# Second attention of a two-layer transformer kernel: queries and keys in four 32-row bands

## What was changed

In the second attention the rows of queries (`x = 0`) and keys (`x = 1`) lie in one tile, `KM[:, o, x]`, each head in a band of 32 partitions of its own: 24 rows of terms and 2 rows for the maxima, which are ones on the key side, set once. Another permutation of the weights (`PERM1`) orders the features. The parts go to DRAM already repeated for the six terms and come back in four transfers, one for each band; the masked copies on VectorE are gone. Each matmul of scores or maxima now takes 26 or 24 rows of one band instead of 128 or 96; `score_pair` issues one of the scores and one of the maxima in turn, of bands that are two apart. A bank `CS` now holds both key halves of one head, and the exponential writes them to two buffers. The distribution of the 32 units over the slots is as before.

```diff
-C_TRI, C_REG, C_CAP, C_IOTA = 1286, 1350, 1358, 1366
+C_TRI, C_REG, C_CAP, C_PERM1, C_IOTA = 1286, 1350, 1358, 1366, 1494
+R1, A1 = 24, 2
...
+    c[16 * (i % 8) + 4 * (i // 8 % 4) + i // 32, C_PERM1 + i] = 1
...
+        def rows1(o, x, j, n):
+            return KM[32 * j:32 * j + n, o, x, :, :]
...
+        parts1 = nc.dram_tensor("parts1", [BUFS, 20, P, T], BF16, kind="Internal").ap()
...
-        e_pout, e_qs, e_ku = event("e_pout", 3, by=16), event("e_qs", 6, by=16), event("e_ku", 3, by=16)
-        e_km = event("e_km", 2, 4)
+        e_pout, e_qs, e_ku = event("e_pout", 3, 5, 16), event("e_qs", 6, 0, 16), event("e_ku", 3, 0, 16)
+        e_km, e_kq, s_aug = event("e_km", 2, 0), event("e_kq", 0, 4, 16), sem("s_aug")
...
-                        sp.dma_start(QS[ROWS:ROWS + 2 * J, ph, :, :].rearrange("p c t -> p (c t)"),
-                                     max_dram[ph, 0:n, :].rearrange("(r c) t -> r (c t)", c=NC8)
-                                     ).then_inc(e_min.sem, 16)
+                        if L == 0:
+                            sp.dma_start(QS[ROWS:ROWS + 2 * J, ph, :, :].rearrange("p c t -> p (c t)"),
+                                         max_dram[ph, 0:n, :].rearrange("(r c) t -> r (c t)", c=NC8)
+                                         ).then_inc(e_min.sem, 16)
+                        else:
+                            for a in range(2):
+                                sp.dma_start(KM[R1 + a:P:32, ph, 0, :, :].rearrange("p c t -> p (c t)"),
+                                             max_dram[ph, 32 * a:32 * a + 32, :].rearrange("(r c) t -> r (c t)", c=NC8)
+                                             ).then_inc(e_min.sem, 16)
...
                         wait(sp, e_split, L, b)
+                        if L:
+                            parts_in(b, o)
+                            return
...
+                def parts_in(b, o):
+
+                    wait(sp, e_kq, L, b - 3, own=w_sp)
+                    two = [PARTS[:, k, :].rearrange("p (x t) -> p x t", x=2) for k in range(3)]
+                    for x, s in ((0, slice(0, 3)), (1, slice(10, 13))):
+                        sp.dma_start(parts1[o, s].rearrange("s p t -> p s t"),
+                                     two[0][:, x, :].unsqueeze(1).to_broadcast([P, 3, T])).then_inc(e_pout.sem, 16)
+                    for x, s in ((0, slice(3, 6, 2)), (1, slice(8, 14, 5))):
+                        sp.dma_start(parts1[o, s].rearrange("s p t -> p s t"),
+                                     two[1][:, x, :].unsqueeze(1).to_broadcast([P, 2, T])).then_inc(e_pout.sem, 16)
+                    sp.dma_start(parts1[o, 4:10:5].rearrange("s p t -> p s t"), two[2]).then_inc(e_pout.sem, 16)
+                    wait(sp, e_pout, L, b, own=w_sp)
+                    wait(sp, e_cmm, L, b - 3)
+                    wait(sp, e_amm, L, b - 3, own=w_sp)
+                    src = parts1[o, 0:16].rearrange("(x s) p t -> x s p t", x=2)[:, 0:6].rearrange(
+                        "x s (d j c) t -> j (s d) x (c t)", d=4, j=4)
+                    for j in range(4):
+                        sp.dma_start(KM[32 * j:32 * j + R1, o, 0:2, :, :].rearrange("p x c t -> p x (c t)"), src[j]
+                                     ).then_inc(e_kq.sem, 16)
...
                 if L:
                     load_gb(0)
+                    sp.wait_ge(s_aug, 3)
                 steps(sp, step)
...
+                        if L:
+                            nc.scalar.activation(PT[:, 2 * G % 4:2 * G % 4 + 2, m * T:m * T + T],
+                                                 CS[n % 3][:, :].rearrange("p (k t) -> p k t", k=2), ACT.Exp
+                                                 ).then_inc(e_exp.sem, 1)
+                            continue
...
-            for k, m in enumerate([PERM, PERM, IDF, IDF, PERM, PERM, IDF, IDF]):
+            for k, m in enumerate([PERM, PERM, IDF, IDF, PERM1, PERM1, IDF, IDF]):
...
-                    if L == 1:
-                        q, c, j = u // 16, u // 2 % 8, 2 * (u % 2)
-                        mm(bank[:, :].rearrange("p (j t) -> p j t", j=2), QS[0:ROWS, o, c, q * P:q * P + P],
-                           KM[0:ROWS, o, j:j + 2, c, :], start=True, stop=True).then_inc(e_amm.sem, 1)
...
+                def score_pair(b, o, G, g, u):
+
+                    n = 4 * (G or 0) + g
+                    if u is not None:
+                        wait(pe, e_amax, L, b + 1, max(u - 2, 0))
+                        c, j, o1 = u // 4, (u + 2) % 4, (o + 1) % 3
+                    if G is not None:
+                        wait(pe, e_exp, L, b, max(n - 2, 0))
+                    for h in range(2):
+                        if G is not None:
+                            x = mm(CS[n % 3][:, T * h:T * h + T], rows1(o, 1, g, R1 + A1)[:, G, P * h:P * h + P],
+                                   rows1(o, 0, g, R1 + A1)[:, G, :], start=True, stop=True)
+                            if h:
+                                x.then_inc(e_cmm.sem, 1)
+                        if u is not None:
+                            y = mm(AB[u % 3][:, T * h:T * h + T], rows1(o1, 0, j, R1)[:, c, P * h:P * h + P],
+                                   rows1(o1, 1, j, R1)[:, c, :], start=True, stop=True)
+                            if h:
+                                y.then_inc(e_amm.sem, 1)
...
-                    wait(pe, e_exp, L, b, n * G + 2 if kb == 0 else n * (G + 1))
+                    wait(pe, e_exp, L, b, n * G + 2 if kb == 0 and L == 0 else n * (G + 1))
...
+                        if s == 0 and s2 and L:
+                            wait(pe, e_kq, L, i + 1)
...
+                        if L:
+                            for k in range(2):
+                                if G is not None or units:
+                                    score_pair(i, ph, G, k, units.pop(0) if units else None)
...
                         if s4 and s < GROUPS[L] // 4:
...
+                        if L:
+                            for k in range(2, 4):
+                                if G is not None or units:
+                                    score_pair(i, ph, G, k, units.pop(0) if units else None)
...
-                    if s1 and (s, k) in (((9, 2), (9, 3)) if L == 0 else ((7, 3), (8, 1), (8, 3), (9, 0))):
+                    if s1 and L == 0 and (s, k) in ((9, 2), (9, 3)):
...
-                        dst = MXv[:, u // 16, u // 2 % 8, 2 * (u % 2):2 * (u % 2) + 2]
+                        dst = MXv[:, :, u // 4, (u + 2) % 4]
...
+            dve.wait_ge(f_yo, TILES0)
+            for o in range(BUFS):
+                v.memset(KM[:, o, 1, :, :], 1.0).then_inc(s_aug, 1)
```

More of the change, by code:

```diff
@@ L253, in build @@
         e_nm, e_nmT, e_mts = event("e_nm", 3), event("e_nmT"), event("e_mts")
-        e_mout, e_min = event("e_mout", by=16), event("e_min", by=16)
+        e_mout, e_min = event("e_mout", by=16), event("e_min", 1, 2, 16)
         e_cmm, e_exp = event("e_cmm", 12, 32), event("e_exp", 12, 32)
@@ L291, in build @@
         PERM, ROT = CON[:, C_PERM:C_PERM + P], CON[:, C_ROT:C_ROT + P]
+        PERM1 = CON[:, C_PERM1:C_PERM1 + P]
         WRAW = KM[:, 0, :, :, :].rearrange("p a b c -> p (a b c)").bitcast(F32)
@@ L820, in max_unit @@
                     wait(pe, e_amax, L, b, max(u - 2, 0))
-                    if L == 1:
-                        q, c, j = u // 16, u // 2 % 8, 2 * (u % 2)
-                        mm(bank[:, :].rearrange("p (j t) -> p j t", j=2), QS[0:ROWS, o, c, q * P:q * P + P],
-                           KM[0:ROWS, o, j:j + 2, c, :], start=True, stop=True).then_inc(e_amm.sem, 1)
-                    elif u < 4:
+                    if u < 4:
                         for h in range(2):
@@ L844, in scores @@
                     for g, (c, j) in enumerate(heads(L, G)[g0:g1]):
[L845 to L851, removed]
+                        mm(CS[n % 3][:, g * w:g * w + w], KM[:, o, j, c, kb * P:kb * P + P],
+                           QS[:, o, c, T - w:T], start=(g == 0), stop=False, skip_group_check=True)
+                    v = CS[n % 3][:, :].rearrange("p (g t) -> p g t", t=w)
+                    mm(v[:, :, 0:P], IDB[:, :], MCB[:, 0:g1 - g0, :],
+                       start=False, stop=True, skip_group_check=True).then_inc(e_cmm.sem, 1)
                 def values(b, o, G, kb):
                     n = len(banks(L))
-                    wait(pe, e_exp, L, b, n * G + 2 if kb == 0 else n * (G + 1))
+                    wait(pe, e_exp, L, b, n * G + 2 if kb == 0 and L == 0 else n * (G + 1))
                     if G % 2 == 0 and kb == 0:
@@ L896, in step @@
                         units = list(chunk(L, s)) if s2 else []
-                        if s == 0 and s2:
+                        if s == 0 and s2 and L:
+                            wait(pe, e_kq, L, i + 1)
+                        elif s == 0 and s2:
                             wait(pe, e_qs, L, i + 1)
@@ L902, in step @@
                             wait(pe, e_v, L, i)
-                        if units:
```

(23 more changed lines are left out.)

## What the kernel has to compute

```python
q = jnp.einsum('bte,fe->btf', query, Wq).reshape(Bsz, Tt, 2 * H, hd).transpose(0, 2, 1, 3)
k = jnp.einsum('bse,fe->bsf', query, Wk).reshape(Bsz, Tt, 2 * H, hd).transpose(0, 2, 1, 3)
v = jnp.einsum('bse,fe->bsf', query, Wv).reshape(Bsz, Tt, H, 2 * hd).transpose(0, 2, 1, 3)
q = q * scaling
scores = jnp.einsum('bhtd,bhsd->bhts', q, k)
attn_w = jax.nn.softmax(scores.astype(jnp.float32), axis=-1).astype(q.dtype)
...
aw = aw[:, :, 0] - lam * aw[:, :, 1]
attn = jnp.einsum('bhts,bhsd->bhtd', aw, v)
```

## Baseline

| | before |
|---|---|
| time, median of 3 runs | 2707.37 us (2706.62 to 2708.53) |
| profiled execution, its own time | 2707.1 us |
| its span | 2705.2 us |
| PE (TensorE matmul) busy | 1989.1 us (74%) |
| PEld (TensorE weight load) busy | 1267.6 us (47%) |
| DVE (VectorE) busy | 1722.7 us (64%) |
| ACT (ScalarE) busy | 1364.4 us (50%) |
| POOL (GpSimd) busy | 1269.4 us (47%) |
| mean granted clock of TensorE | 0.89 |

### Its profile

How to read it: one execution, slowest core, us unless ns; L and a number is a source line. 1 busy time by engine, 2 the same in 40 slices (tenths; PEclk the granted TensorE clock), 3 DMA queues, 4 the chain that set the end, 5 groups by cost and what they waited for, 6 DMA issues and landing times.

```text
span 2705.2 us, 62436 instructions
## 1 busy us (share of the span) xinstructions
PE 1989.1 (74%) x16390; PEld 1267.6 (47%) x16391; DVE 1722.7 (64%) x4608; ACT 1364.4 (50%) x2969; POOL 1269.4 (47%) x1712
## 2 busy tenths in 40 slices
PE   3677777777777639997688778888788888888420
PEld 2445454545454439996244444444444444444320
DVE  3566666666666532221788888888888888885223
ACT  1345454545444414443476666666676666776110
POOL 1144444444444431112256556665566656665235
PEclk6788889989888969998799999999999999999675
DMA  8122222222222122221221122212222122220344
GB/s 238 48 67 65 70 64 70 64 70 60 75 59 75 43 61 72 70 70 49 67 58 51 49 60 59 61 47 51 63 59 57 46 57 61 58 55 15 91 119 99
DMA packets 181387, 180.78 MB, mean 67 GB/s; under 512 B 31570, under 2 KB 151522, under 8 KB 181104
## 3 DMA queue, kind: packets, MB, share of 16 engines
q1 hardware_dynamic: 168816, 153.18, 20.5%
q0 software_dynamic: 12288, 24.42, 3.4%
HBM read 115.85 MB, written 62.42 MB: 66 GB/s over the span
## 4 chain that ended last, share of the span: by engine, by line
PE 34%; issue 20%; DVE 12%; POOL 10%; ACT 9%; DMA 7%; SPq 2%; ACTq 1%; DVEq 1%; POOLq 1%
PE OB L862 5%; PE CS L845 5%; PE CS L1034 5%; PE AB L823 4%; PE AB L1022 3%; ACT PT L709 3%; POOL xs L1695 2%; DMA GY<-ys,GI 2%; DVE MX L1347 2%; DMA parts_dram<-PARTS 1%; POOL RSTD L1577 1%; ACT PARTS L691 1%; POOL QK L1648 1%; POOL RES L1651 1%; DVE KM L1329 1%
## 5 line engine op out<-in xcount | busy, mean ns | idle before, releaser
L1347 DVE TENSOR_REDUCE MX<-AB 128x2 f32<-128x512 f32 (+1 forms) x1408 | 931.2, 681 | 311.8 <-PE AB L823 152.3
L709 ACT ACTIVATE PT<-CS 128x512 f32<-128x512 f32 x1408 | 758.9, 600 | 167.3 <-PE CS L845 127.2
L845 PE MATMUL CS<-QS,KM 128*128 128x256 bf16 (+1 forms) x3072 | 543.7, 271 | 32.3 <-ACT PT L709 29.6
L823 PE MATMUL AB<-KM,QS 96*128 96x512 bf16 x1024 | 403.9, 406 | 59.0 <-DVE MX L1347 39.3
L862 PE MATMUL OB<-PT,VB 128*32 128x256 f32 (+1 forms) x6144 | 386.9, 370 | 0.0
L845 PEld LDWEIGHTS CS<-QS,KM 128*128 128x128 bf16 x3072 | 280.5, 102 | 210.3 <-ACT PT L709 75.1
L862 PEld LDWEIGHTS OB<-PT,VB 128*32 128x32 f32 x6144 | 161.9, 109 | 157.7 <-issue 85.3
L1677 POOL TENSOR_TENSOR X<-X,YG 128x256 f32 (+1 forms) x64 | 53.9, 842 | 305.2 <-DVE YG L1316 305.2
L716 ACT ACTIVATE TOK<-MI 128x144 f32<-128x144 f32 x192 | 55.7, 290 | 272.7 <-PE MI L886 272.2
L823 PEld LDWEIGHTS AB<-KM,QS 96*128 96x128 bf16 x1024 | 102.7, 100 | 192.1 <-DVE MX L1347 135.2
L1658 POOL TENSOR_TENSOR RMS<-RMS,NHALF 128x32 f32<-128x32 f32 x32 | 174.3, 5448 | 5.4 <-POOL RMS L1656 5.0
(11 more groups left out here) (258 smaller groups left out, 3638.3 us busy)
## 6 DMA issues: line engine op xcount, KB each, us to landing
parts_dram<-PARTS SPq DMA_DIRECT2D x192, 128.0 KB, 2.0
QS<-parts_dram SPq DMA_DIRECT2D x384, 64.0 KB
MB<-mod_dram SPq DMA_DIRECT2D x64, 320.0 KB, 3.4
KU<-parts_dram SPq DMA_DIRECT2D x64, 192.0 KB
KM<-xs SPq DMA_DIRECT2D x71, 128.0 KB, 2.1
ys<-OT SPq DMA_DIRECT2D x71, 128.0 KB, 1.7
KU<-parts_dram SPq DMA_DIRECT2D x64, 128.0 KB
X<-in_L_attn_x SPq DMA_DIRECT2D x8, 512.0 KB, 7.2
```

The source lines that it names most:

```text
L709: nc.scalar.activation(PT[:, (2 * G + kb) % 4, g0 * w:g1 * w], CS[n % 3][:, :], ACT.Exp).then_inc(e_exp.sem, 1)
L823: mm(bank[:, :].rearrange("p (j t) -> p j t", j=2), QS[0:ROWS, o, c, q * P:q * P + P], KM[0:ROWS, o, j:j + 2, c, :], start=True, stop=True ...
L845: x = mm(CS[n % 3][:, g * w:g * w + w], KM[:, o, j, c, kb * P:kb * P + P], QS[:, o, c, T - w:T], start=(g == 0), stop=bool(L), skip_group_ ...
L1347: v.tensor_reduce(dst, src, AX.X, ALU.max).then_inc(e_amax.sem, 1)
```

## Measured

The edit cost 1.9% of the run time.

The kernel after takes 2751.31 us (median of 4 runs, 2748.19 to 2774.23), beside 2707.95 us before: ratio 1.0186, 95% interval 1.0157 to 1.0216. The medians lie 43 us apart, and the ratio stands for 50 us; 2612 us had been forecast.

The account below looks back on a forecast made before the run. VectorE bounds the step with the hand-over of the maxima, TensorE and ScalarE close behind. 1.6 + 1.6 - 0.2 = 3.0 us a step, times 32, less 3, gives 93 us: 2612 us predicted, range 2555 to 2670.

Parts of the forecast that it names:

- The masked copies are worth 1.6 us a step: Second attention, VectorE: dropping four masked copies saves 1.6 us a step in the sum, of about 3.0 us they take.
- Matmuls of two bands overlap, worth 1.6 us a step: Second attention, TensorE: overlapping scores and maxima cut the paired part by a third to a half; 1.6 us a step counted.
- It ends slower if short-row matmuls don't overlap and TensorE falls to its lower clock: Slower case, second attention: no overlap plus 1.2 GHz, or late wider transfers; 2 us a step more, 2770 us; chance 0.06.
- The added transfers and waits cost 0.2 us a step and 3 us once: Second attention: maxima returning in two transfers cost 0.1 to 0.3 us a step, one start-up fill about 3 us.
- The doubled writes may miss the start of the next step: Split terms written twice as wide, 768 instead of 384 KB a step, have half a step of room; missing it means slower.

## Looking back

### Why the prediction was wrong, and what the runs showed

The main cause of the slowdown is TensorE's clock, and the few rows of its matmuls bring it down. In the second attention the granted clock fell from 0.96 to 0.77 when the scores and maxima went from 128 and 96 rows to 26 and 24. Two runs isolate it. The kernel before, with those matmuls cut to 32 rows (which leaves out most of the product terms) and nothing else changed, took 3269 us instead of 2703, at a clock of 0.55. The kernel after, with matmuls of 128 rows in the place of the short ones (an identity as weights, which leaves out the scores), took 2706 us at a clock of 0.95, 45 us less than with the short ones.

**The masked copies are worth 1.6 us a step: right.** The kernel before with three of the four copies left out took 2665 us instead of 2705, 1.25 us a step for three, about 1.5 to 1.7 for four. The place was right as well: the time from the end of a step's last reduction to the write of the maxima fell from 4.1 to 3.2 us (means of 25 steps).

**Matmuls of two bands overlap, worth 1.6 us a step: the mechanism was right, and the step that failed was to count the gain at the clock of before.** The traces show scores and maxima starting 0.01 us apart. The Trainium skill ("TensorE: Matmul & The Clock Gate", Why this matters for your kernels, the row on small-K matmuls) states that matmuls in distinct row groups run concurrently, and the trace agrees. With the two matmuls of a pair put in the same band, so that within a pair they run one after the other, the kernel took 2929 us instead of 2751, so this overlap is worth about 178 us here; neighbouring pairs still overlapped, so the whole overlap was not priced. But it mostly pays back what the rows cost: the average of 0.77 between the two levels means half speed for about 46% of the stretch, and there every other matmul, also those with the values, streams at half speed.

**"It ends slower if short-row matmuls don't overlap and TensorE falls to its lower clock": the condition was wrongly joined.** They did overlap, and the clock fell all the same; the end came out at 2751 us, and that it is near the 2770 us named is chance. The idea behind it, that a TensorE with idle time slows down, fits the short spells after the hand-over between two steps (in the kernel before a clock of 0.60 for 8 us behind 3.18 us of idle time), but not the loss. TensorE was busy 95% of the time at a clock of 0.55 with 32 rows, and 82% at 0.96 with full ones; one more full matmul ahead of each pair made it busier and the kernel 12% slower than before, the clock staying near 0.8. The Trainium skill ("TensorE: Matmul & The Clock Gate", What's actually happening) says that the clock follows how busy the engine has been recently; these runs differ from that reading as long as busy means time with a matmul in flight.

**The added transfers and waits cost 0.2 us a step and 3 us once: mis-sized.** At nearly the same clock and with the same columns streaming, the form with bands and without copies (128 rows, 2706 us) should have gained some 50 us for the copies, and gained nothing. So the new form costs about 1.6 us a step. Some of it lies in the hand-over of the maxima. From the end of the last reduction to the first score of the next step it takes 9.9 us before, 8.7 with three copies left out and 9.6 in the 128-row form (means of 25 steps), so at least 0.9 us of the 1.6 is lost there. Issuing the maxima's way back takes 1.05 us as two transfers against 0.27 us as one, yet from its start to the first score it is 3.5 us against 3.3 before, so little of that shows. Moving the joined wait for the reduction behind the first score changed nothing (2749 us). What else costs was not isolated; the 128-row form has a weight load more in each pair too.

**The doubled writes may miss the start of the next step: they didn't.** The trace shows no wait for them in the steady steps.

Put together from the ratios, in us against 2705 (so that the whole is 50 and not the 43 of the medians): copies away -49; rest of the new form +52; full rows to short ones, with a pair in one band, +226; overlap within the pairs -178; sum +50, each term rounded. The first is scaled from three copies to four, the others are differences of runs. The forecast held the first and a part of the fourth, and had neither the second at its size nor the third at all.

### What to carry to other kernels

Before cutting matmuls down to a few rows, look at what else TensorE streams in that stretch: if the granted clock falls, every matmul there pays, and the gain from overlap must outweigh it. In a stretch that keeps TensorE about 80% busy or more, read the granted clock of a first trial before anything else; the busy share didn't foretell it here. And measure a hand-over from end to end, because a shorter part of it (the copies) can be lost again in the next one.

### What the runs showed of the hardware

- Matmuls of 24 to 32 rows let the clock fall although TensorE is in use nearly all the time: clock 0.55 at 95% busy with 32 rows, 0.59 at 89% with 24 and 26 rows and a pair in one band, 0.77 when the pair overlaps in two bands, 0.95 with 128 rows. With 32 rows there is a stretch of 54 us at 0.50 in which TensorE is busy for 53. More overlap went with a higher clock, against what had been expected.
- The full rows had an identity as weights, so nearly all of the weights were zeros, and the clock still stayed at 0.95.
- At one clock, a matmul of few rows streams no faster than one of many: at full clock those of 26 and 24 rows and 256 columns in one band start 0.11 us apart, like those of 128 rows. The four matmuls of a pair take about 0.44 us in a single band and about 0.24 us in two.
- Going from matmuls of 128 rows to those of a band and back costs about 0.1 us each way at full clock. Between short maxima and the transposes of 128 rows (L942), which write other banks, the starts lie 0.20 us apart in the kernel after in either direction, and 0.11 us with 128 rows throughout. A full matmul of 512 columns and a pair take 0.63 us, where the columns alone would take 0.21 + 0.24.
